# Self-attention mask of a three-layer attention block: from a TensorE matmul into the scores' PSUM bank to a fused add-and-minimum on VectorE

## The edit

The plain scores of the self-attention layer are no longer masked on TensorE. Its matmul for the mask is left out, and so is the wait for the mask; the score matmul opens its bank itself, as in the cross-attention layer. VectorE's one maximum over two heads becomes two instructions, one per head: each adds the mask tile to the scores, multiplies by -1, writes the result of 256 columns to a scratch tile in SBUF, and accumulates the minimum along the row into the negated maximum. They wait for the unit two before, whose scratch tile they write over. The transposed scores keep their mask matmul.

```diff
+        masked = ring("masked", 2, [P, 2, TOKENS])
...
                     if us == 0:
                         pe.wait_ge(stacked[r], stacked_by(ts))
-                        if l == SELF:
-                            pe.wait_ge(*mask_dve.upto(ts, "bias"))
...
-                    if l == SELF:
-                        nc.tensor.matmul(dst_s[:, :], ident_b[:],
-                                         sm_q[r][:, qt:qt + 1, :].broadcast_to([P, 2, TOKENS]),
-                                         start=True, stop=False)
...
-                                     l, e == heads_n - 1))
+                                     l if l == CAUSAL else CROSS, e == heads_n - 1))
...
             def reduce_unit(t, u):
                 qt, h0, heads_n, keys = s_unit(layer(t), u)
                 dve.wait_ge(*s_written.upto(t, u))
+                if layer(t) == SELF:
+                    n = S_BASE[t] + u
+                    dve.wait_ge(s_read.sem, n - 1)
+                    for e in range(heads_n):
+                        ins = nc.vector.tensor_tensor_reduce(
+                            masked[n % 2][:, e, :], S_BANK[n % 3][:, e * keys:(e + 1) * keys],
+                            sm_q[t % RING][:, qt, :], -1.0, 3e38, ALU.add, ALU.min,
+                            neg_max[t % 2][:, qt, h0 + e:h0 + e + 1])
+                    ins.then_inc(s_read.sem, 1)
+                    return
```

## The computation

```python
q = _linear(q_in, wq, bq).reshape(B, Sq, NUM_HEADS, D_K).transpose(0, 2, 1, 3)
k = _linear(kv_in, wk, bk).reshape(B, Sk, NUM_HEADS, D_K).transpose(0, 2, 1, 3)
...
scores = jnp.einsum('bhqd,bhkd->bhqk', q, k) / jnp.sqrt(jnp.asarray(D_K, q.dtype))
scores = jnp.where(mask == 0, jnp.asarray(-1000000000.0, scores.dtype), scores)
attn = jax.nn.softmax(scores, axis=-1)
out = jnp.einsum('bhqk,bhkd->bhqd', attn, v)
out = out.transpose(0, 2, 1, 3).reshape(B, Sq, D_MODEL)
return _linear(out, wo, bo)
...
x = _layernorm(tgt + t2, ln1_g, ln1_b)
```

## Baseline

| | |
|---|---|
| median of 3 runs | 593.34 us (591.71 to 599.87) |
| profiled execution | 591.77 us, span 590.0 us, granted TensorE clock 0.972 |
| TensorE matmuls | 509.4 us busy (86%), x4752 |
| VectorE | 358.5 us (61%), x784 |
| ScalarE | 297.4 us (50%), x617 |
| GpSimd | 256.6 us (43%), x518 |
| chain that ended last | TensorE 70%, VectorE 12%, ScalarE 10% |
| mask matmuls of the plain scores, L441 | x128, first at 177.5 us, last at 377.5 us |

### One profiled run, no edit

The page is one execution under the profiler, slowest core; times in us unless marked ns, Lnnn a source line. Parts: engine busy times, 40 slices in busy tenths (PEclk is TensorE's granted clock), DMA queues, the critical chain, the costliest instruction groups (busy, mean ns, idle before and its releaser), DMA issues.

```text
span 590.0 us, 12566 instructions
## 1 busy us (share of the span) xinstructions
PE 509.4 (86%) x4752; PEld 252.1 (43%) x4752; DVE 358.5 (61%) x784; ACT 297.4 (50%) x617; POOL 256.6 (43%) x518
## 2 busy tenths in 40 slices
PE   3499899999999999999898898997789888888963
PEld 2254455555555443433333333333344444443443
DVE  5765667766774656556555555567567677666231
ACT  2015555555654455455455545556565665666511
POOL 8313537555743435352333423424454464435431
PEclk9999999999999999999999999999899999999775
DMA  7513231332232030312213022022122312300000
GB/s 234 131 38 75 57 65 41 64 56 55 48 55 64 23 56 20 55 29 49 51 21 56 16 43 51 12 53 50 35 36 50 61 31 51 56 11 12 11 3 15
DMA packets 49754, 28.61 MB, mean 48 GB/s; under 512 B 3472, under 2 KB 49312, under 8 KB 49568
## 3 DMA queue, kind: packets, MB, share of 16 engines
q1 hardware_dynamic: 49696, 27.82, 22.9%
HBM read 7.29 MB, written 1.05 MB: 14 GB/s over the span
## 4 chain that ended last, share of the span: by engine, by line
PE 70%; DVE 12%; ACT 10%; issue 3%; POOL 1%; SPq 1%; DMA 1%; POOLq 0%; ACTq 0%; DVEq 0%
PE bank L494 15%; PE bank L465 14%; PE bank L551 5%; PE bank L414 5%; ACT p_sb L657 5%; PE bank L541 5%; PE bank L460 5%; PE bank L585 4%; PE bank L513 4%; DVE neg_max L744 4%; PE bank L441 4%; PE bank L593 3%; PE bank L525 2%; DVE stacks L277 2%; PE bank L506 2%
## 5 line engine op out<-in xcount | busy, mean ns | idle before, releaser
L744 DVE TENSOR_REDUCE neg_max<-bank 128x2 f32<-128x512 f32 (+1 forms) x352 | 238.7, 687 | 175.7 <-PE bank L465 173.3
L657 ACT ACTIVATE p_sb<-bank 128x512 f32<-128x512 f32 x352 | 208.5, 598 | 220.0 <-PE bank L465 218.3
L465 PE MATMUL bank<-stacks 52*128 52x256 bf16 (+3 forms) x1536 | 149.0, 269 | 5.1 <-DVE neg_max L744 3.0
L494 PE MATMUL bank<-p_sb,v_sb 128*32 128x256 f32 (+1 forms) x1536 | 114.0, 381 | 4.7 <-ACT p_sb L657 4.1
L897 POOL CAST max_part<-neg_max 128x16 bf16<-128x16 f32 x48 | 9.5, 198 | 233.7 <-DVE neg_max L744 233.7
L465 PEld LDWEIGHTS bank<-stacks 52*128 52x128 bf16 (+1 forms) x1536 | 57.5, 96 | 97.2 <-issue 66.5
L494 PEld LDWEIGHTS bank<-p_sb,v_sb 128*32 128x32 f32 x1536 | 33.1, 109 | 42.6 <-issue 24.3
L414 PE MATMUL bank<-sm_k,ident_b 128*128 128x512 bf16 x128 | 49.4, 386 | 0.0
L441 PE MATMUL bank<-sm_q,ident_b 128*128 128x512 bf16 x128 | 48.6, 380 | 0.0
L460 PE MATMUL bank<-causal_q,ident_h 64*128 64x256 bf16 (+1 forms) x192 | 40.5, 298 | 9.0 <-DMA stacks<-qk_part 5.6
L541 PE MATMUL bank<-x_t,w_sb 128*128 128x256 f32 x128 | 39.3, 433 | 6.1 <-ACT hid_t L683 5.4
(11 more groups left out here) (93 smaller groups left out, 611.3 us busy)
## 6 DMA issues: line engine op xcount, KB each, us to landing
stacks<-qk_part SPq DMA_DIRECT2D x288, 64.0 KB
sm_int<-self_mask SPq DMA_DIRECT2D x8, 256.0 KB, 2.8
w_sb<-w SPq DMA_DIRECT2D x3, 512.0 KB, 9.6
stacks<-max_rows SPq DMA_DIRECT2D x96, 6.0 KB
row<-bias_row SPq DMA_DIRECT2D x1, 1152.0 KB, 7.4
xs<-x SPq DMA_DIRECT2D x8, 128.0 KB, 2.3
ctx_in<-ctx SPq DMA_DIRECT2D x8, 128.0 KB, 2.7
out<-x SPq DMA_DIRECT2D x8, 128.0 KB, 1.8
```

The costliest lines, as they stand in the source:

```text
L465: mm = nc.tensor.matmul(dst, lhs, rhs, start=(l == CROSS), stop=(l == CROSS or last), skip_group_check=(l == CAUSAL))
L494: mm = nc.tensor.matmul(O_BANK[32 * g:32 * g + 32, (i // 2) * TOKENS + q0:(i // 2 + 1) * TOKENS], v_window(r, kt, 4 * i + g), p_sb[:, kt, ...
L657: nc.scalar.activation(p_sb[:, kt, h0:h0 + heads_n, q0:TOKENS], T_BANK[(S_BASE[t] + u) % 2][:, :].rearrange("p (h q) -> p h q", h=heads_n) ...
L744: nc.vector.tensor_reduce(neg_max[t % 2][:, qt, h0:h0 + heads_n], S_BANK[(S_BASE[t] + u) % 3][:, :].rearrange("p (h k) -> p h k", h=heads_ ...
```

## Forecast, written ahead of the run

The prediction took TensorE to set the pace in the self-attention stage. It summed 28 - 2 - 6 = 20 us saved, forecasting 574 us with a range of 564 to 590.

## On the chip

Run time went down by 3.5%.

The change makes the kernel faster: the ratio to the kernel before is 0.9649, with a 95% interval of 0.9594 to 0.9705. Against the 593.42 us of before (median of 20 runs) that is 20.8 us less, or 572.6 us. The ratio leaves out runs more than 1.5% above the fastest of their kernel, so that only 5 of the change's 20 runs are in it.

A forecast was written before the change was run, and what follows sets the result against it.

The forecast's parts named there:

- The main cause: Self-attention stage: TensorE sets the pace, busy 19.30 of 21 us in two stretches, and the mask matmul is on its chain.
- The first term: Self-attention scores on TensorE: taking away 128 mask matmuls of 0.22 us each takes 28 us off the path.
- The second term: VectorE in the self-attention stage: the slower add-and-minimum gives back 2 us on the chain and 6 us in waits.
- 2 us on the chain: Once a slot, where the chain passes through VectorE's maximum into the head normalisation: 0.2 us x 8 lost.
- short waits: Self-attention slots, where VectorE also has normalisation and statistics to do: 0.8 us a slot, 6 us lost.
- three banks: Self-attention scores: three banks keep TensorE from waiting for a single slow read by VectorE.
- The strongest way to the other side: Self-attention: at 0.7 us per head VectorE sets the pace, about 612 us; slower by over 2% was given 0.12.

## Afterwards

### Why the prediction was right, and which of its steps were not

**The main cause: right.** TensorE set the pace in the self-attention stage, and 128 matmuls that stood on its path are gone. With only these left out and VectorE's old maximum kept, the kernel took 0.9605 of the time before, 23.4 us less; with the whole change 0.9649, 20.8 us less; with the matmuls put back as dead work under the new VectorE form 1.0048, so that nothing of the gain was left. The two halves add up: 23.4 - 2.8 = 20.6 us against the 20.8 us of the whole. These are gains at or near full clock.

**The first term, 28 us for the matmuls: too large.** It was 128 x 0.22 us, as if every one lay on the path. They gave 23.4 us (interval 20.3 to 26.5). The chain of the kernel before could have told it. Taken over the whole stage, 177 to 380 us, its shares by line are:

```profile
by line: PE bank L465 18.5%; PE bank L494 17.4%; PE bank L414 13.9%; PE bank L441 12.2%; PE bank L585 4.2%; PE bank L513 3.7%; DVE neg_max L744 3.4%; ACT p_sb L657 3.2%; PE bank L541 3.2%; PE bank L551 3.0%; PE bank L525 2.5%; PE bank L593 
```

The mask matmul, L441, has 12.2% of 203 us, 24.8 us and not 28, and that lies within the measured interval.

**The second term, 8 us given back by VectorE: too large as well.** It rested on 430 to 450 ns for each head's add-and-minimum, 0.86 to 0.90 us a unit in place of 0.687, which gave 2 us on the chain and 6 us of short waits. The add that it was priced by was not the only twin, as three adds of that shape took 395 to 422 ns, but the price held: the pass took 421 ns. Yet a pass starts 0.345 us after the one before it, overlapping its end, so that two heads take 0.69 us from start to start; the old maximum's follower started 0.61 us behind it. The new form costs 0.08 us more a unit and not 0.2. The mistake was to add durations of pipelined instructions instead of the distance between their starts. What the new form cost in all is 2.8 us by the run with the matmuls put back (interval 0.1 to 5.7) and 2.6 us by the difference of the two ratios. The traces at full clock say less: with the matmuls put back the eight slots of the stage took 201.08 us against 200.06 us before, 1.0 us more, and without them three slots took 73.65 us with the new form and 73.00 us with the old maximum, 0.22 us a slot. The Trainium skill, "VectorE: DVE Perf Modes", section "Two Vector instructions with no wait between them", says that an operation that also writes out its accumulator is two instructions; the trace agrees, with 256 passes and 256 reads of 84 ns.

**The short waits: there, but not from the new form.** The prediction held that three banks keep TensorE from waiting for a slow read, and put short waits beside the new form's cost. In three slots at full clock TensorE's weight loads for the scores waited 2.8 us for VectorE in the changed kernel and 2.6 us with the old maximum and no mask matmul; before, none of its waits there is put down to VectorE's maximum. So these waits come with the matmul's absence, whichever form VectorE runs.

The sum, 28 - 8 = 20 us, was met by two errors that cancel: measured it is 23.4 - 2.8. That 574 us lies so near the 572.6 us by the ratio is in part luck. The strongest way to the other side, 0.7 us for each head, so that VectorE sets the pace, did not happen.

**What the prediction left out: the clock.** It reckoned at full clock, as the rows of before stood. Without the 128 matmuls the granted clock fell to half once a slot in both traces of the changed kernel, from 256 us on, and a slot then took 24.02 us where 21.13 us were measured at full clock with the matmul gone and the old maximum kept. In the profiled run, two slots of the cross-attention layer lost some 10 us more: 24.03 and 24.60 us, where before took 18.10 and 20.20 us. That is why the median of all runs moved by 1.0% only, from 593.42 to 587.47 us, with the mean clock of the change's runs between 0.915 and 0.978. With four dead matmuls a slot put back the runs were at 578.31 to 581.86 us and 0.955 to 0.971, and with the four elsewhere in the slot at 577.6 to 584.01 us and 0.961 to 0.970.

### What to carry to other kernels

Price a matmul to be taken away by its share of the chain over the whole stage, not by its count, and price a new instruction, and the one that it replaces, by the distance between two starts in a back-to-back stretch, not by their durations. When the engine that sets the pace gets less to do, ask next whether its clock stays: look at the spread of the runs and at the granted clock by stretch, since a gain at full clock can be taken back by half clock. A few dead matmuls may cost less than the clock they keep (here a slot of 21.77 us with four of them, 21.13 us without them and with the old maximum, 24.02 us with a fall), which only runs can tell.

### What was not expected of the hardware

The granted clock of TensorE fell from 1.00 to 0.50 in the middle of a stage, after three stretches of 20 us in which it was busy 17.4 to 19.2 us at full clock, and came back some 7 us later, slot after slot at the same place. One and the same program (mask matmul left out, old maximum kept) took 568.91 us in one run and 591.66 us in another, at mean clocks of 0.971 and 0.924. Nearly equal stretches, 3.21 and 2.77 of 4 us busy in one kernel and 3.23 and 2.71 in the other, were followed by full clock in the first and by half clock in the second. In the cross-attention layer, which the change doesn't touch, every trace has a fall, that of the kernel before too (0.60 from 424 to 428 us). In the changed kernel's profiled run two slots there, from 397.51 and 421.54 us on, took 24.03 and 24.60 us, where those of before took 18.10 us, at full clock, and 20.20 us, with its fall. In a second trace of the changed kernel they took 19.57 and 20.95 us.

The Trainium skill, "TensorE: Matmul & The Clock Gate", section "What's actually happening", has the clock gated between two levels by a monitor of TensorE's recent activity, which runs free of the kernel's start, so that the point of transition behind the first matmuls varies from run to run. The trace agrees with the two levels, 0.50 and 1.00 in stretches that lie wholly in one. In the middle of the kernel the two traces of the changed kernel have their falls in the same stretches of the self-attention stage (from 256, 280, 304, 328 and 352 us) and differ behind it. What decides in this kernel between a run that keeps the clock and one that doesn't stays open. With 32 more matmuls in the stage, four a slot, two traces, one of each placement, show one fall in the stage between them, and the eight runs have mean clocks of 0.955 to 0.971.
